# Prefetched mixing weights, layer weights in six pieces and half-image offset units in a four-layer convolution network

## The chip, the cores and the metric

The kernel runs on one core of one Trainium2 chip. The time is the device time of one launch in microseconds (us), the whole network on a batch of eight images. The core has a matrix engine (TensorE, PE in the rows; its weight loads are PEld), VectorE (DVE), ScalarE (ACT), GpSimd (POOL) and SyncE (SP), which mostly starts DMAs. ACT and POOL can start DMAs too. Each engine takes its own instructions in order. A stage of this kernel ends when all its engines and its last transfers are done, and the next one starts behind a barrier.

## The reference, cut to what matters

The input x is 8 x 32 x 128 x 128 in fp32. Four residual layers follow each other, each on a group norm of x:

```python
x = x + _L0_conv_ref(_gn(x), w1r, w1i, w2r, w2i, bias)      # spectral convolution
x = x + _L1_conv_ref(_gn(x), A, conv_w, conv_b, ...)        # graph convolution
x = x + _L2_conv_ref(_gn(x), ...)                           # deformable convolution
x = x + _L3_conv_ref(_gn(x), freq_weight)                   # 3x3 convolution

def _L0_conv_ref(x, w1r, w1i, w2r, w2i, bias):
    x_ft = jnp.fft.rfft2(x)
    out_lo = jnp.einsum('bixy,ioxy->boxy', x_ft[:, :, :M1H, :M2H], w1)
    out_hi = jnp.einsum('bixy,ioxy->boxy', x_ft[:, :, -M1H:, :M2H], w2)
    ...
    out = jnp.fft.irfft2(out_ft, s=(h, w))
    return out + bias

def offset_branch(x, dw_w, dw_b, bn_g, bn_b, pw_w, pw_b):    # in _L2, for x and for y
    h = conv2d(x, dw_w, dw_b, padding=1, groups=x.shape[1])
    h = jax.nn.relu(batchnorm(h, bn_g, bn_b))
    return conv2d(h, pw_w, pw_b, padding=0)
```

The change touches the mode mixing (the two `einsum`s: 32 input by 32 output channels for 64 x 32 modes), the products of small weights that layers 1 to 3 need, and the end of `offset_branch`: its norm, relu and 1x1 convolution to nine offsets an axis.

## The kernel before

The stages run one after another: `spectral_forward` (tile names `fw_`), `spectral_mix` (`mx_`), `spectral_inverse` (`iv_`), `load_weights` (`wt_`), `graph_conv` (`gc_`), `middle` (`md_`), `norm_coefficients` twice (`nx_`, `ny_`), `offsets` (`of_`), `deformable` (`df_`) and `closing` (`cl_`).

`spectral_forward` takes the images one by one. SP loads image n+2 (2.1 MB) when the row products of image n are done (semaphore `r_full`); DVE normalises, PE multiplies by the transform matrices, ACT empties into `F`. POOL has nothing to do there.

`spectral_mix` works in eight chunks of four mode rows. A chunk of weights `WT` is 2.1 MB, eight DMAs on SP, double-buffered; the loads start with this stage. POOL first zeroes and then fills the operand `FC`. A chunk is two of 16 results, each 64 small products on PE in one PSUM bank; DVE copies the bank out, and ACT stores it to `spec` in DRAM in eight DMAs with addresses from a register. On every engine this is a loop `Fori` whose body is two chunks.

`load_weights` loads some 24 small tensors, then does 75 products of small weights on PE (lines 1433 to 1442), and DVE turns them into the operands of the later stages (`Z`, `LP`, `LX`, `LY`, `L3`, `gl`, lines 1450 to 1479). Nothing else runs beside it.

`norm_coefficients` makes scale and shift of the two batch norms from the statistics that `middle` left; it runs once for x and once for y, ahead of the block of `offsets`.

`offsets` takes eight images in tiles of 512 columns, eight tiles to an image. SP loads the two branches (`of_hi`, 4.2 MB an image, two buffers), ACT applies norm and relu in place (line 1141). For each tile PE makes the offsets of both axes on 18 of every 32 rows of one bank (lines 1165 and 1167), ACT, POOL and DVE split them into three bf16 parts (lines 1151, 1174, 1188, 1192), and DVE clips them into `HE` (line 1185). At the end of an image SP stores `HE` to `edge` (eight DMAs of nine rows by 16 KB, 1.2 MB) and the parts to `offset` (four DMAs of 18 rows by three runs of 8 KB, 1.8 MB), all on its one queue, behind the load of a later image (lines 1111, 1119, 1124). ACT and DVE wait for these stores before they write a buffer again (`sent`).

## Time and profile before

| | us |
|---|---|
| median of 3 runs | 4106.99 (4104.31 to 4108.35) |
| profiled execution, its own time | 4101.67 |
| its span | 4100.0 |
| forward | 0 to 224 |
| mixing | 224 to 346.6 |
| inverse | 346.6 to 552.6 |
| layer weights | 552.6 to 598.5 |
| graph convolution and middle | 598.5 to 1379 |
| coefficients | 1379 to 1390 |
| offsets | 1390 to 1645 |
| deformable and closing | 1645 to 4100 |

PE is busy for 86% of the span, DVE 64%, ACT 55% and POOL 45%; but the average is made by the deformable stage, in which PE hardly ever rests. The stages that the change touches are all ahead of it, and read quite differently. A window row has, for a stretch, the busy time of each engine with the number of its instructions, then the granted clock of PE as a share of full speed (1.00 is 2.4 GHz, 0.50 is 1.2 GHz), the busy share of the 16 DMA engines (it can pass 1 where transfers overlap), and GB/s.

### The profile page before, as it was taken

Reading aid. Unit: us, or ns where it says so; the run is one execution under the profiler, and the core shown is the slowest. Engines: PE = TensorE matmul, PEld = TensorE weight load, DVE = VectorE, ACT = ScalarE, POOL = GpSimd, SP = SyncE. Lnnn points to the kernel's source line nnn. Section 1 sums busy time; section 2 is a strip of 40 time slices with the busy share of each in tenths; the row PEclk is TensorE's granted clock in tenths of the full one; section 3 lists DMA queues with packets and bytes.
Section 4 is the critical chain, followed back from the end, with each engine's and each line's share of the span. In section 5 each row is a group of like instructions: output and inputs, shape, how many; then the busy total and the mean of one; then the engine's idle time right before and its main releaser. Section 6 shows DMA issues by size and latency. Waiting matters only on the chain. (4 is left out here: it accounts for less than half of the span.)

```text
span 4100.0 us, 149507 instructions
## 1 busy us (share of the span) xinstructions
PE 3531.0 (86%) x64719; PEld 2196.5 (54%) x64719; DVE 2631.6 (64%) x4231; ACT 2252.8 (55%) x2886; POOL 1856.9 (45%) x1721
## 2 busy tenths in 40 slices
...
GB/s 106 62 173 154 190 93 208 167 225 181 229 198 206 160 254 196 58 39 86 52 68 62 61 75 61 37 90 49 72 59 57 77 58 42 86 53 49 99 245 188
DMA packets 399202, 473.99 MB, mean 116 GB/s; under 512 B 51384, under 2 KB 329656, under 8 KB 383964
## 3 DMA queue, kind: packets, MB, share of 16 engines
...
## 5 line engine op out<-in xcount | busy, mean ns | idle before, releaser
L1653 POOL TENSOR_SCALAR df_t<-df_t 128x1024 f32<-128x1024 f32 x1024 | 1065.7, 1041 | 893.3 <-ACT df_t L1707 893.2
L1707 ACT ACTIVATE df_t<-df_a 128x1024 f32<-128x1024 f32 x1024 | 1048.1, 1024 | 651.0 <-PE df_a L1798 651.0
L1727 DVE TENSOR_SCALAR df_t<-df_d 128x1024 f32<-128x1024 f32 x1024 | 1247.1, 1218 | 116.3 <-PE df_d L1798 115.9
L1850 PE MATMUL df_o<-df_t,df_zs 128*32 128x128 f32 x36864 | 1221.2, 276 | 0.7 <-DVE df_u L1745 0.7
L1850 PEld LDWEIGHTS df_o<-df_t,df_zs 128*32 128x32 f32 x36864 | 945.8, 110 | 321.8 <-issue 191.0
L1831 PE MATMUL df_z<-df_wz,df_x 32*128 32x288 f32 x4096 | 775.3, 454 | 6.1 <-POOL df_x L1673 5.8
L1713 ACT ACTIVATE df_zs<-df_z 128x576 f32<-128x576 f32 x1024 | 661.7, 646 | 7.6 <-PE df_z L1831 7.6
L1733 DVE TENSOR_SCALAR df_t<-df_s 128x512 f32<-128x512 f32 x512 | 353.9, 691 | 259.1 <-PE df_s L1798 258.8
L1798 PE MATMUL df_d<-df_ix,net_sel 7*128 7x512 bf16 (+1 forms) x2048 | 485.8, 380 | 0.0
L1798 PE MATMUL df_a<-df_ix,net_sel 7*128 7x512 bf16 (+1 forms) x2048 | 398.3, 386 | 0.6 <-DVE df_zt L1760 0.6
L1831 PEld LDWEIGHTS df_z<-df_wz,df_x 32*128 32x128 f32 x4096 | 307.6, 183 | 11.3 <-POOL df_x L1673 6.7
L1860 PE MATMUL df_o<-df_e,df_z 128*32 128x128 f32 x4096 | 206.0, 273 | 3.4 <-DMA df_z<-first 3.4
L1798 PEld LDWEIGHTS df_a<-df_ix,net_sel 7*128 7x128 bf16 (+1 forms) x2048 | 96.2, 91 | 205.0 <-issue 202.9
L1165 PE MATMUL of_f<-of_hi,early_PW 128*128 128x512 f32 x256 | 142.8, 685 | 57.9 <-DVE of_t_r L1188 39.8
L1798 PE MATMUL df_s<-df_ix,net_sel 10*128 10x512 bf16 x512 | 192.0, 375 | 0.0
L1377 PE MATMUL cl_c<-cl_s,net_L 128*32 128x512 f32 x768 | 171.8, 600 | 10.3 <-POOL cl_s L1258 10.3
L1058 PE MATMUL md_c<-md_s,early_LP 128*32 128x512 f32 x768 | 178.3, 592 | 0.0
L1058 PE MATMUL md_c<-md_s,early_LX 128*32 128x512 f32 x768 | 178.3, 592 | 0.0
L1058 PE MATMUL md_c<-md_n,early_LX 128*32 128x512 f32 x768 | 175.6, 592 | 0.0
L1058 PE MATMUL md_c<-md_n,early_LP 128*32 128x512 f32 x768 | 175.6, 592 | 0.0
L474 ACT ACTIVATE iv_z<-iv_z 128x512 f32<-128x512 f32 x32 | 19.1, 597 | 278.4 <-PE iv_z L433 278.4
L1377 PE MATMUL cl_c<-cl_n,net_L 128*32 128x512 f32 x768 | 171.5, 600 | 0.0
...
## 6 DMA issues: line engine op xcount, KB each, us to landing
...
```

What stands on the lines that cost most here:

```text
L1058: mm = pe.matmul(ps[fill % NB][32 * q:32 * q + 32, :], wt[kinds[m][0]][:, x, q, :], t[:, i:i + 4, x:x + W], start=(x == 0), stop=(x == 2))
L1165: pe.matmul(ps_f[n % NB][:], wt["PW"][:, m, :], HI[:, b % 2, m, 512 * c:512 * c + 512], start=(m == 0), stop=False)
L1377: mm = pe.matmul(ps[n % NB][32 * q:32 * q + 32, :], wt["L3"][:, x, q, :], t[:, d, i:i + 4, x:x + W], start=(x == 0), stop=(x == 2))
L1653: g.tensor_scalar(t, t, 1.0, 0.0, ALU.min, ALU.max).then_inc(clipped, 1)
L1707: act.activation(t, ps_a[:], ACT.Relu).then_inc(a_read, 1)
L1713: act.activation(Zs[:, n % 2, 2 * i:2 * i + 2, :], ps_z[:, :, 0:N9], ACT.Copy).then_inc(z_read, 1)
L1727: v.tensor_scalar(t, ps_d[:], 0.0, 1.0, ALU.max, ALU.min).then_inc(d_read, 1)
L1733: v.tensor_scalar(T[:, n % 2, 8], ps_s[:], 0.0, 1.0, ALU.max, ALU.min).then_inc(s_read, 1)
L1798: return pe.matmul(out, wt["sel"][r, taps.index(tap), :], ixv[r, :, P * j:P * j + P], start=True, stop=True)
L1831: mm = pe.matmul(ps_z[:, x, 0:N9], X[a][r, P * j:P * j + P], WZ[r, a, :], start=True, stop=True)
L1850: mm = pe.matmul(ps_o[32 * q:32 * q + 32, 0:P], Zs[:, n % 2, q, 32 * k:32 * k + 32], T[:, n % 2, slot(k), P * q:P * q + P], start=(start a ...
L1860: pe.matmul(ps_o[32 * q:32 * q + 32, 0:P], Z0[:, P * j + 32 * q:P * j + 32 * q + 32], E[:, P * j:P * j + P], start=False, stop=False)
```

## The change

Seven things are edited.

- Forward: POOL loads the first three chunks of mixing weights into three buffers (`NW = 3`), one when two, four and six images have their row products behind them.
- Mixing: the loops are written out, so PE has the code of 16 results instead of four. SP loads chunks 3 to 7, each when the chunk three before it is done. A result goes to `spec` in four DMAs of 128 runs of 512 bytes with fixed addresses instead of eight of 64; `spec` is laid out anew for it.
- The products of layer weights go into the mixing stage. Their loads stand first on ACT; PE does one of six pieces behind each of the chunks 1 to 6; DVE does a part behind result 5 and the rest behind the last result.
- The two norm coefficients are made inside the block of `offsets`, whose loads wait for none of them.
- `offsets` goes by units of half an image: five input buffers, three output buffers (a buffer is now half an image), five banks in place of four. The stores wait for the load of a later image no more.
- The two axes have 64 rows each of a bank (nine of every 16 in use), and PE makes them as two products of 64 columns.
- `edge` is stored by ACT (two of four quarters, four DMAs a unit) and by POOL (the other two, four DMAs); SP keeps `offset`, in eight DMAs a unit of nine rows by three runs of 4 KB.

```diff
+            @block.gpsimd
+            def _(g):
+                for n in range(NW):
+                    g.wait_ge(r_full, (2 * n + 2) * NR)
+                    load_modes(g, w, WT, w_first[n], n)
...
+NW, CH = 3, 4
+def load_modes(eng, w, WT, landed, n):
+    for q in range(4):
+        for x in range(2):
+            src = w[q].rearrange("c o (n x) y -> n c o (x y)", x=CH)
+            eng.dma_start(WT[32 * q:32 * q + 32, n % NW, 16 * x:16 * x + 16],
+                          src[n][:, 16 * x:16 * x + 16]).then_inc(landed, 16)
...
-                with sp.Fori(1, M1 // CH // 2) as i:
-                    for k in range(2):
-                        sp.wait_ge(full, (2 * i + k - 1) * (CH // 2))
-                        alone(sp, passed)
-                        load(2 * i + k, k)
+                for n in range(NW, NM):
+                    sp.wait_ge(full, HALF * (n - NW + 1))
+                    load_modes(sp, w, WT, w_in[n % NW], n)
...
-                with pe.Fori(0, M1 // CH // 2) as i:
-                    for k in range(2):
-                        pe.wait_ge(w_in[k], 128 * (i + 1))
-                        pe.wait_ge(f_in, 4 + 2 * (2 * i + k + 1))
-                        for j in range(CH // 2):
-                            n = (2 * i + k) * (CH // 2) + j
-                            pe.wait_ge(read, n + 1)
-                            alone(pe, passed)
-                            for y in range(M2 // 2):
-                                for g in range(4):
-                                    m = (2 * j + g // 2) * M2 + 16 * (g % 2) + y
-                                    mm = pe.matmul(ps[j % 2][32 * g:32 * g + 32, 32 * y:32 * y + 32], WT[:, k, :, m],
-                                                   FC[:, k, m].rearrange("p h f -> p (h f)"), start=True, stop=True)
-                            mm.then_inc(full, 1)
+                pe.wait_ge(zeroed, 4)
+                for n in range(NM):
+                    k = n % 2
+                    if n < NW:
+                        pe.wait_ge(w_first[n], 128)
+                    else:
+                        pe.wait_ge(w_in[n % NW], 128 * (n // NW))
+                    pe.wait_ge(f_in, 2 * (n + 1))
+                    for j in range(HALF):
+                        i = HALF * n + j
+                        if i >= 2:
+                            pe.wait_ge(read, i - 1)
+                        for y in range(M2 // 2):
+                            for g in range(4):
+                                m = (2 * j + g // 2) * M2 + 16 * (g % 2) + y
+                                mm = pe.matmul(ps[i % 2][32 * g:32 * g + 32, 32 * y:32 * y + 32], WT[:, n % NW, :, m],
+                                               FC[:, k, m].rearrange("p h f -> p (h f)"), start=True, stop=True)
+                        mm.then_inc(full, 1)
+                    if 1 <= n < NM - 1:
+                        weights_products(pe, made, n - 1)
+                    if n == NM - 2:
+                        weights_turn(pe, made)
...
+                for i in range(NP):
+                    v.wait_ge(full, i + 1)
+                    if i >= 2:
+                        v.wait_ge(sent[i % 2], 64 * (i // 2))
+                    v.tensor_copy(out[:, i % 2], ps[i % 2][:].rearrange("p (y x b) -> p x y b", x=4, b=B)).then_inc(read, 1)
+                    if i == 5:
+                        weights_parts(v, made)
+                    if i == NP - 1:
+                        weights_finish(v, made)
...
+                weights_loads(a, made)
+                for i in range(NP):
+                    a.wait_ge(read, i + 1)
+                    dst = spec[i].rearrange("(par o) (x kh f) -> par kh o x f", par=2, x=4, kh=2)
+                    for g in range(4):
+                        a.dma_start(dst[g // 2, g % 2], out[32 * g:32 * g + 32, i % 2].rearrange("o x y b -> o x (y b)")).then_inc(sent[i % 2], 16)
+                    if i == 5:
+                        weights_scalar(a, made)
...
-    NB = 4
+    NB, NI, NO = 5, 5, 3
+    NU, CU = 2 * B, NCH // 2
...
+        def store_edges(eng, u, groups, sent):
+            k, (b, e) = u % NO, divmod(u, 2)
+            eng.wait_ge(edged, CU * (u + 1))
+            for q in groups:
+                for a in range(2):
+                    p0 = 64 * (1 - a) + 16 * q
+                    eng.dma_start(edge[b, a, q][:, HALF * e:HALF * (e + 1)], HE[p0:p0 + K9, k]).then_inc(sent[k], 16)
...
+                def store(u):
+                    k, (b, e) = u % NO, divmod(u, 2)
+                    r = slice(HALF * e, HALF * (e + 1))
+                    sp.wait_ge(low, CU * (u + 1))
+                    sp.wait_ge(mid, CU * (u + 1))
+                    sp.wait_ge(high, CU * (u + 1))
                     for q in range(4):
-                        for a in range(2):
-                            r = 32 * q + K9 * (1 - a)
-                            sp.dma_start(edge[b, a, q], HE[r:r + K9, k]).then_inc(sent[k], 16)
-                    sp.wait_ge(low, NCH * (b + 1))
-                    sp.wait_ge(mid, NCH * (b + 1))
-                    sp.wait_ge(high, NCH * (b + 1))
-                    for q in range(4):
-                        sp.dma_start(off[b, :, :, q, :], parts[32 * q:32 * q + 2 * K9, k]).then_inc(sent[k], 16)
-                load(0)
-                load(1)
-                for b in range(B):
-                    if b + 2 < B:
-                        load(b + 2)
-                    store(b)
-                for k in range(2):
-                    sp.wait_ge(sent[k], 192 * (B // 2))
+                        for m in range(2):
+                            p0 = 64 * m + 16 * q
+                            sp.dma_start(off[b, K9 * m:K9 * (m + 1), :, q, r], parts[p0:p0 + K9, k]).then_inc(sent[k], 16)
+                for u in range(NI):
+                    load(u)
+                for u in range(NU):
+                    store(u)
+                    if u + NI < NU:
+                        load(u + NI)
...
+                coefficients_scalar(a, sems, cx)
+                coefficients_scalar(a, sems, cy)
+                a.wait_ge(sems.ready, 3)
...
+                    if u and c == 0:
+                        store_edges(a, u - 1, (2, 3), sent)
+                    if u + 2 < NU and c == 2:
+                        rectify(u + 2)
+                store_edges(a, NU - 1, (2, 3), sent)
...
-                        pe.matmul(ps_f[n % NB][:], wt["PW"][:, m, :], HI[:, b % 2, m, 512 * c:512 * c + 512],
-                                  start=(m == 0), stop=False)
-                    pe.matmul(ps_f[n % NB][:], wt["gl"][:], wt["gr"][:], start=False, stop=True).then_inc(full, 1)
+                        pe.matmul(ps_f[n % NB][64 * m:64 * m + 64, :], wt["PW"][:, m, :], HI[:, u % NI, m, 512 * c:512 * c + 512],
+                                  start=True, stop=False)
+                    for m in range(2):
+                        mm = pe.matmul(ps_f[n % NB][64 * m:64 * m + 64, :], wt["gl"][:, 64 * m:64 * m + 64], wt["gr"][:], start=False, stop=True)
+                    mm.then_inc(full, 1)
...
+                    if n % CU == CU - 1:
+                        store_edges(g, n // CU, (0, 1), soft)
+                for k in range(NO):
+                    g.wait_ge(soft[k], 64 * ((NU - k + NO - 1) // NO))
...
+def weights_products(pe, t, piece):
+    ps, fus = t.ps, t.fus
+    if piece == 0:
+        pe.wait_ge(t.m_in, 16 * len(t.multiplied))
+    if piece < 2:
+        for k in range(K9):
+            pe.matmul(ps[piece][:, 32 * k:32 * k + 32], t.dsc[:, piece, k, :], fus[:, 2 - piece, :], start=True, stop=True)
+    if piece == 2:
+        for x in range(3):
+            for p in range(4):
+                pe.matmul(ps[2][:, P * x + 32 * p:P * x + 32 * p + 32], t.cw[:, p, x, :], fus[:, 0, :], start=True, stop=True)
+        pe.matmul(ps[3][:, 0:1], t.fz[:].rearrange("m q o -> m (q o)"), t.cb[:], start=True, stop=True)
+    if piece > 2:
+        for o in range(11 * (piece - 3), min(11 * (piece - 2), C)):
+            mm = pe.matmul(ps[4][:, 9 * o:9 * o + 9], t.fT[:, o, :], t.cm[:], start=True, stop=True)
+    if piece == 5:
+        mm.then_inc(t.made, 1)
...
-        load_weights(nc, sems, d, wt)
...
-        norm_coefficients(nc, sems, "nx", 1, stx, P, wt["share"][:], wt["gbx"], cox)
-        norm_coefficients(nc, sems, "ny", 2, sty, P, wt["share"][:], wt["gby"], coy)
...
+                WT = s0.sb("w", [P, NW, C, CH * M2])
+                w_first = [s0.sem(f"w_first{k}") for k in range(NW)]
+                spectral_forward(nc, sems, x, d, F, w, WT, w_first)
+                spectral_mix(nc, sems, w, F, spec, WT, w_first, d, wt)
+            spectral_inverse(nc, sems, x, spec, d, d["l0_bias"], x1, gstat)
...
+            with Stage(nc, sems, "pre") as s1:
+                st1, stx, sty = (s1.sb(n, [P, B * NCH, 6]) for n in ("st1", "stx", "sty"))
+                cox, coy = (s1.sb(n, [P, 2]) for n in ("cox", "coy"))
+                graph_conv(nc, sems, x1, gstat, wt, d, y1, st1)
+                middle(nc, sems, y1, x1, st1, wt, d["pair"], GS, x2, xt, hx, hy, up, stx, sty)
+                offsets(nc, sems, hx, hy, stx, sty, cox, coy, wt, off, edge)```

The order of PE's instructions in the mixing stage before, from its loop's head to its end (`mx_m` is a bank, `mx_fc` and `mx_w` the operands; x64 are the products of one result):

```order
605 L314 ISA
606 L317 ISA
607 L320 ISA
608 L325 MATMUL mx_m<-mx_fc,mx_w 32x32 x64
609 L320 REGISTER_ALU
610 L325 MATMUL mx_m<-mx_fc,mx_w 32x32 x64
611 L317 ISA
612 L320 REGISTER_ALU
613 L325 MATMUL mx_m<-mx_fc,mx_w 32x32 x64
614 L320 REGISTER_ALU
615 L325 MATMUL mx_m<-mx_fc,mx_w 32x32 x64
617 L314 COMPARE_AND_BRANCH
```

and the same place after (`l_w` are the weights, `mx_p` the banks of the layer weights):

```order
604 L329 MATMUL mx_m<-mx_fc,l_w 32x32 x256
605 L1458 MATMUL mx_p<-mx_fus,mx_dsc 128x32 x9
606 L329 MATMUL mx_m<-mx_fc,l_w 32x32 x128
607 L1458 MATMUL mx_p<-mx_fus,mx_dsc 128x32 x9
608 L329 MATMUL mx_m<-mx_fc,l_w 32x32 x128
609 L1462 MATMUL mx_p<-mx_fus,mx_cw 128x32 x12
610 L1463 MATMUL mx_p<-mx_cb,mx_fz 128x1
611 L329 MATMUL mx_m<-mx_fc,l_w 32x32 x128
612 L1466 MATMUL mx_p<-mx_cm,mx_fT 128x9 x11
```

The loop of four results is gone, every product stands in the code by itself, and the pieces stand between chunks.

ACT's queue at the head of the mixing stage after (before, a loop of `spec` stores with register addresses stood here alone); between the first and the last row shown with `in_` stand 22 more such loads:

```order
76 L1446 DMA mx_dsc<-in_dsc 32x2304
...
96 L1448 DMA net_eye<-in_eye 128x128
97 L356 DMA spec<-mx_out 128x1x128 [waits mx_read]
98 L356 DMA spec<-mx_out 128x1x128 x3
99 L356 DMA spec<-mx_out 128x1x128 [waits mx_read]
100 L356 DMA spec<-mx_out 128x1x128 x3
```

The small loads come ahead of the first store, and a result has four stores.

SP's queue in the offset stage before, from the first store on (`of_hi` is the input, `of_he` and `of_parts` the outputs):

```order
313 L1119 DMA edge<-of_he 9x4096 [waits of_edged]
314 L1119 DMA edge<-of_he 9x4096 x7
315 L1124 DMA offset<-of_parts 54x1x4096 [waits of_high,of_mid,of_low]
316 L1124 DMA offset<-of_parts 54x1x4096 x3
317 L1111 DMA of_hi<-branch_x 128x2048 [waits of_full]
318 L1111 DMA of_hi<-branch_y 128x2048
319 L1111 DMA of_hi<-branch_x 128x2048
320 L1111 DMA of_hi<-branch_y 128x2048
```

and after, SP's first, then POOL's:

```order
294 L1126 DMA offset<-of_parts 27x1x2048 [waits of_high,of_mid,of_low]
295 L1126 DMA offset<-of_parts 27x1x2048 x7
296 L1115 DMA of_hi<-branch_x 128x2048 [waits of_full]
297 L1115 DMA of_hi<-branch_y 128x2048
```

```order
305 L1190 CAST of_parts<-of_t_r 128x512 [waits of_rest] x4
306 L1105 DMA edge<-of_he 9x2048 [waits of_edged]
307 L1105 DMA edge<-of_he 9x2048 x3
```

SP's queue loses the edge stores, and POOL's, in which only casts stood, takes four behind every fourth cast.

## Rows read from the trace of the kernel before

**Rows 1.** Windows: busy time of PE, PEld, DVE, ACT, POOL; clock, DMA share, GB/s.

```profile
262.00:325.00 63.00, 24.25 (x1503) 23.11 (x1495) 6.92 (x10) 0.00 (x0) 15.13 (x8) 0.53 1.05 198
325.00:346.60 21.60, 0.00 (x0) 0.00 (x0) 1.38 (x2) 0.00 (x0) 0.00 (x0) 0.50 0.17 43
561.00:588.30 27.30, 27.04 (x126) 26.95 (x126) 0.05 (x1) 0.52 (x1) 0.00 (x0) 0.50 0.00 1
```

**Rows 2.** Mixing: who waited for whom, with total, times, longest.

```profile
DVE mx_out L336 <- DMA spec<-mx_out: 77.7, 14, 9.8
```

**Rows 3.** ACT's stores: durations (ns min/median/max) by line, then the last 31 in time.

```profile
L348 ACTq DMA_DIRECT2D spec<-mx_out x128: 584/585/1487, 240.5 to 344.3; - x128
```

```profile
321.55 23.34 ACTq L348 DMA_DIRECT2D spec<-mx_out  x31
```

**Rows 4.** Mixing's first pass in time: start, us, engine, line, idle before, its end.

```profile
231.68 7.74 POOL L298 COPY mx_fc<-l_f 64x2048 f32<-64x2048 f32 x4
```

```profile
237.40 2.35 PE L325 MATMUL mx_m<-mx_fc,mx_w 128*32 128x32 f32 x145 [14.46 <-DMA mx_w<-in_w2i]
...
244.72 1.87 PE L325 MATMUL mx_m<-mx_fc,mx_w 128*32 128x32 f32 x111 [4.98 <-issue]
...
248.68 2.10 PE L325 MATMUL mx_m<-mx_fc,mx_w 128*32 128x32 f32 x127 [0.59 <-issue]
...
254.09 1.90 PE L325 MATMUL mx_m<-mx_fc,mx_w 128*32 128x32 f32 x114 [3.30 <-issue]
```

**Rows 5.** The layer-weight stage in time, DVE's end of it, and the next stage.

```profile
588.25 0.82 DVE L1450 COPY net_Z<-wt_p 128x288 f32<-128x288 f32 x2 [41.04 <-PE wt_p L1439]
...
591.59 0.28 DVE L1467 CAST early_gl<-wt_g 4x128 bf16<-4x128 f32 x1 [0.47 <-PE wt_g L1442]
...
595.83 2.41 DVE L1479 COPY net_L<-wt_p 32x96 f32<-32x96 f32 x12
598.49 5.06 SPq L661 DMA_DIRECT2D gc_gs<-gstat  x8
```

**Rows 6.** The forward stage in time: DVE before the mean of the last image.

```profile
193.05 0.17 DVE L162 COPY fw_mean<-fw_s 128x16 f32<-128x16 f32 x1 [9.30 <-PE fw_s L188]
```

**Rows 7.** Windows of the offset stage, columns as in rows 1.

```profile
1406.90:1612.00 205.10, 160.90 (x320) 54.37 (x320) 116.70 (x192) 93.47 (x94) 64.26 (x64) 0.87 0.67 231
1612.00:1640.50 28.50, 0.00 (x0) 0.00 (x0) 0.19 (x1) 0.00 (x0) 0.00 (x0) 0.50 0.50 120
```

```profile
1400.00:1405.00 5.00, 0.00 (x0) 0.00 (x0) 0.00 (x0) 2.26 (x2) 0.00 (x0) 0.50 1.01 421
...
1415.00:1420.00 5.00, 5.00 (x13) 1.62 (x11) 3.71 (x7) 2.48 (x3) 1.62 (x2) 1.00 0.00 0
1420.00:1425.00 5.00, 5.00 (x12) 1.84 (x13) 2.44 (x6) 3.84 (x5) 1.47 (x2) 1.00 0.00 0
...
1465.00:1470.00 5.00, 4.94 (x7) 1.75 (x8) 5.00 (x9) 0.11 (x1) 3.02 (x3) 0.54 0.55 228
...
1540.00:1545.00 5.00, 5.00 (x10) 1.77 (x10) 1.58 (x3) 0.37 (x1) 1.23 (x2) 0.87 0.97 333
...
1635.00:1640.00 5.00, 0.00 (x0) 0.00 (x0) 0.00 (x0) 0.00 (x0) 0.00 (x0) 0.50 0.46 98
```

**Rows 8.** The coefficients, the offset stage's start and the next stage, in time.

```profile
1379.35 1.89 DVE L559 BATCH_NORM_AGGREGATE nx_co_ag<-early_stx 128x2 f32<-128x384 f32 x1 [2.81 <-PEq L810]
...
1390.26 0.32 SPq L1111 DMA_DIRECT2D of_hi<-branch_x  x1
...
1406.87 3.78 PE L1165 MATMUL of_f<-of_hi,early_PW 128*128 128x512 f32 x4 [18.09 <-ACT of_hi L1141]
...
1413.23 0.38 PE L1167 MATMUL of_f<-early_gr,early_gl 4*128 4x512 bf16 x1
```

```profile
1645.57 13.71 DVE L1766 MEMSET df_ix<- 128x16384 bf16 x1 [33.38 <-issue]
```

**Rows 9.** Offset stage: who waited for whom.

```profile
ACT of_parts L1151 <- DMA offset<-of_parts: 43.2, 6, 13.0
```

387 lines of the change are left out of this document (164 added, 223 removed).

## Prediction

> **What bounds the kernel now.** I read the windows first, stage by stage, because the busy shares of the whole span are those of the deformable stage, which the change leaves alone. In three places ahead of it the core waits, and each has another cause.
>
> The mixing stage ends at 346.6. PE is busy for 24 of 63 us in it, and DMA is at 198 GB/s with a share over 1; the last 21.6 us have 43 GB/s and hardly any work [rows 1]. The waits say who is last: DVE stands 77.7 us for the `spec` stores [rows 2]. These come from ACT, which never pauses: 31 of them take 23.34 us, 0.75 each, so eight make 6.0 us a result and the 128 some 104 us [rows 3]. So ACT's issuing is the bound, and DMA is close behind while the weights load.
>
> The layer-weight stage is 45.9 us (552.6 to 598.5) of a chain with nothing beside it: loads, 27.0 us of PE [rows 1], 10 us of DVE [rows 5].
>
> The offset stage is a DMA stage. It starts with 11 us of coefficients (1379.4 to 1390.3) and 16.6 us until PE starts [rows 8]; then come 205 us at 231 GB/s and a tail of 28.5 us at 120, with a share of 0.50 [rows 7]. Loads alone run at 421 GB/s with a share of 1.01. Where stores run alone the share is 0.55, and 9/16 is 0.56: nine rows keep nine engines busy, at 228 GB/s. Mixed they make 333. There are 10 us and more in which nothing moves at all (1415 to 1425). PE, DVE, ACT and POOL are busy for 161, 117, 93 and 64 of the 205 us. ACT waits 43.2 us for `offset` stores [rows 9].
>
> **Forward: +2 us (0 to 8).** Three times POOL's weights (2.1 MB) move beside an image of 2.1 MB. At about 200 GB/s [rows 1] an image takes 10.5 us, and twice that beside as many bytes. DVE has its part done 9.30 us before it gets the mean [rows 6], so 1.2 us of each would show, 3.6 in all; none if SP's four DMAs, issued first, stay ahead; 8 if the image comes last. I take 2.
>
> **Mixing: -21.6 us (-33 to +3).** The start hardly moves: the weights are there, but POOL's zeroing and first two copies end at 231.68 + 3.87 = 235.5 [rows 4], against PE's start at 237.4. From there I sum two chains and take the later.
>
> PE: 16 results of 2.10 us [rows 4] are 33.6, the six pieces 27.0. A third term is not in the diff's intent. Every result is code of its own now. In the first pass of the old loop PE stood before new code for 4.98, 0.59 and 3.30 us, ended by "issue", with no semaphore waited for [rows 4]; later passes have none of it. The mean is 2.96. Behind a piece of 4 to 6 us the code has time to come, so 9 of the 15 later results pay it: 26.6. PE's end is then 235.5 + 33.6 + 27.0 + 26.6 = 322.7, or 296 with no such wait. Behind it DVE copies (0.7) and finishes the layer weights: 0.82 and 591.59 to 598.24, together 7.5 us [rows 5]. That is 331, or 304.
>
> DMA: five chunks and the stores of 14 results, 14.2 MB, move from 239.7 on. At 198 GB/s [rows 1] the last chunk is in at 311.4; two results, a copy and DVE's end add 12.4, which makes 324. At the 231 of rows 7 it would be 314.
>
> I take 325, between the chains and near the DMA sum. The low end is 314; the high end is 349, from nine code waits of the longest 4.98 us. ACT doesn't bind: the 24 small loads, at under 0.5 us, are issued by 236, before the first result (238); four stores make 3.0 us a result by instruction, or 6.0 if the twice as many runs are what costs, which ends at 336, inside the range. DVE's part behind result 5 is some 3 us beside waits. The mixing's granted clock is 0.53 before [rows 1], and I cost it at that level.
>
> **Layer weights: -45.9 us.** The stage goes whole; what stays of it (27.0 on PE, 7.5 on DVE) is already in the sum above. Ahead of it the inverse stage ends as before, and the graph stage's own loads start where the weights' loads did.
>
> **Offsets: -34 us (-11 to -60).** The loads leave at 1379.4 instead of 1390.3. Five units, 10.5 MB, take 25 us at 421 GB/s. The coefficients run beside them and end near 1390; two relus of 2 us and PE starts at about 1394 instead of 1406.9; the first stores go at about 1406. Left are 23.1 MB of loads at 333 GB/s, 69 us, 17.7 MB of stores at 228, 78 us, and the last two images' 5.9 MB at the tail's 120, 49 us: 196 us, so 1602 instead of 1640.5, a gain of 38. The same budget for the kernel before is 20 + 76 + 78 + 49 = 223 us for 240 us without the idle stretch, 8% short. With 8% added the end is 1618 and the gain 23. I take 34, nearer to the first, since the waits for buffers [rows 9] are what five and three buffers shorten. The bounds: only the 11 us of the head, or 60 where the last two images run at 228 too (25 us).
>
> The rest hides behind these 200 us. PE's products as two of 64 columns cost at most one short product more a tile (0.38 us [rows 8], 24 in all, on 161), or half as much as now if they run side by side. ACT has 93 us and 64 stores of 0.6 to 0.75, 142 in all; at the longest 1.49 of rows 3 it would be 189. POOL has 64 and 64 stores, 112 at 0.75; DVE 117. If DMA were free, ACT would be next. PE's wait on DVE has five banks to hide in. Behind POOL's wait for `edged` only its casts are queued, and DVE has clipped by then; behind ACT's stand copies that have three buffers.
>
> The Trainium skill (DMA: Bandwidth & Descriptors, "Why a DMA increments its semaphore by 16 and not by 1") says that a DMA from SP or ACT runs on the lowest-numbered k engines, k being the largest divisor up to 16, and one from GpSimd on k engines from a cursor that goes round. The share of 0.55 in rows 7 agrees for SP. By it the POOL half of `edge` would be spread over all sixteen, some 9 us less for the nine that bind; no row shows GpSimd's, and my sum leaves it out.
>
> **The sum.** +2 - 21.6 - 45.9 - 34 = -99.5 us. Against the profiled execution (4101.67) that is 4002; the median of the runs lies 5.3 above it, at 4106.99, so I predict 4007.
>
> **The rivals.**
> - Cold code binds the mixing. For it: the 4.98 us, and that DMA, which brings the code, is still full. Against it: the pieces give it time. The stage ends at about 343 instead of 325: 4025. Chance 0.15.
> - The offset stage gains more, since the last images' stores run at 228 GB/s or find other engines: an end near 1583, 4107 - 65.5 - 60 = 3981. For it: 0.55 of the engines work at 228 in one row and at 120 in another. Against it: the tail has nothing beside it and is slow all the same. Chance 0.15.
> - Other queues bring nothing. The same bytes go over the same nine engines, so only the head's 11 us are won: 4030. The skill's rule "Issuing engines are not separate DMA queues" (same page) says this of the two queues: they save the time to start a DMA. The share of 0.55 bears it out, but my sum needs no more from the queues; what I count is the idle stretch and the earlier start. Chance 0.10.
> - Slower: three queues that store at once push all stores to the slowest rate seen, 98 GB/s [rows 7]. 23.6 MB take 241 us; with 69 of loads from 1406 the stage ends at 1716, 76 later than before, against -65.5 elsewhere: 4117. It decides from 102 GB/s down. Chance 0.02.
> - Anything else 0.02, and the forecast 0.56.
>
> **Range and chances.** The range takes in the first two rivals and the third: 3968 to 4042. A measurement tells 0.2%, about 8 us, from no change. Faster by more 0.97, within 0.01, slower 0.02.
>
> **What would show it.** Forward: DVE's wait for the last mean still above zero, and the mixing starting by 232. Mixing: PE's idle before line 329 ended by "issue" (some 27 us in all), the last DMA of weights at about 311, DVE's end some 8 us behind the last copy, the inverse stage's first loads near 327. No layer-weight stage between inverse and graph. Offsets: PE starting near 1394 less what was won before, no window without traffic until the loads end, a share near 0.55 where stores are alone, the last stores at 120 GB/s again. I would be wrong if ACT's stores of `edge` held up the relus so that PE waits on ACT, if the code waits were gone, or if any stage behind the offsets changed its length.

## The result, and the profile after

The changed kernel takes 4051.89 us (median of 4 runs, 4049.62 to 4055.69) against 4106.99 in the table above; beside the runs of the kernel before on the same chip the ratio is 0.9865 (95% interval 0.9848 to 0.9882). It is faster, as forecast, but by 55 us where the sum had 99.5, and 4051.9 lies outside the range of 3968 to 4042. Its profiled execution has a span of 4049.9 us, 50.1 below that of before; the stages below add up to these 50.1. By stage, from the first instruction of one to that of the next:

| stage | before, us | after, us | difference | forecast |
|---|---|---|---|---|
| forward | 224.3 | 229.1 | +4.8 | +2 (0 to 8) |
| mixing | 122.4 | 114.4 | -8.0 | -21.6 (-33 to +3) |
| inverse | 206.0 | 215.0 | +9.0 | none |
| layer weights | 45.9 | gone | -45.9 | -45.9 |
| graph and middle | 780.8 | 779.5 | -1.3 | none |
| coefficients and offsets | 266.2 | 258.6 | -7.6 | -34 (-11 to -60) |
| deformable and closing | 2454.4 | 2453.3 | -1.1 | none |

**Forward.** The waits of the forward stage show DVE waiting for the image four times; before, it was once, for 12.6 us:

```profile
DVE fw_st L161 <- DMA fw_x<-in_x: 42.0, 4, 12.7
```

The longest is the first image, which nothing hides in either kernel. The other three are 9 to 11 us each, behind POOL's three prefetches.

**Mixing.** Windows of the changed kernel (columns as in rows 1), the first over PE's whole mixing, the second over DVE's end:

```profile
240.50:335.00 94.50, 61.34 (x2175) 59.40 (x2175) 14.48 (x27) 0.52 (x1) 26.49 (x14) 0.55 0.83 154
335.00:343.50 8.50, 0.24 (x18) 0.11 (x7) 7.93 (x42) 0.00 (x0) 0.00 (x0) 0.70 0.29 63
```

PE is busy for 61.3 of 94.5 us, the 33.6 + 27.0 of the forecast; 33.2 us are idle. The waits say what for:

```profile
DVE mx_out L343 <- PE mx_m L329: 113.8, 16, 36.0
...
PE mx_m L329 <- issue: 30.8, 10, 5.9
...
PE mx_p L1458 <- issue: 2.4, 1, 2.4
```

DVE, which waited 77.7 us for stores [rows 2], waits for PE now, and PE for "issue" (30.8 + 2.4 = 33.2): no semaphore, no DMA of weights. In time (the four rows that answer to the PE rows of rows 4):

```profile
240.50 2.45 PE L329 MATMUL mx_m<-mx_fc,l_w 128*32 128x32 f32 x148 [12.73 <-POOL mx_fc L310]
244.63 2.12 PE L329 MATMUL mx_m<-mx_fc,l_w 128*32 128x32 f32 x128 [1.69 <-issue]
248.52 2.12 PE L329 MATMUL mx_m<-mx_fc,l_w 128*32 128x32 f32 x128 [1.77 <-issue]
255.27 1.84 PE L329 MATMUL mx_m<-mx_fc,l_w 128*32 128x32 f32 x108 [4.63 <-issue]
```

ACT's stores are half as many and no longer than those of rows 3:

```profile
L356 ACTq DMA_DIRECT2D spec<-mx_out x64: 577/622/1593, 243.4 to 339.4; - x64
```

**Inverse.** One group of eight loads is issued in 5.98 us where the others take 3.7 to 4.7, and PE waits 15.55 us behind it where 8 to 9 is usual (9.16 at this place before). SP and PE in time:

```profile
433.25 5.98 SPq L403 DMA_DIRECT2D iv_g<-spec  x8
439.42 5.57 SPq L407 DMA_DIRECT2D iv_x<-in_x  x8
```

```profile
454.67 0.43 PE L442 MATMUL iv_z<-iv_er,iv_g 128*32 128x128 f32 x1 [15.55 <-DMA iv_x<-in_x]
```

**Offsets.** The start is as forecast: loads leave with the stage, and PE starts 14.4 us later instead of 27.5 [rows 8].

```profile
1338.00 0.32 SPq L1115 DMA_DIRECT2D of_hi<-branch_x  x1
```

```profile
1352.44 1.98 PE L1177 MATMUL of_f<-of_hi,early_PW 128*64 128x512 f32 x4 [5.38 <-ACT of_hi L1148]
```

What follows is not. The windows are, in order, the loads alone, all the rest, the first stores, a piece of the middle and the tail.

```profile
1338.00:1352.40 14.40, 2.35 (x8) 2.01 (x8) 6.57 (x20) 4.49 (x5) 0.00 (x0) 0.50 0.94 377
1352.40:1592.00 239.60, 140.64 (x384) 25.42 (x384) 118.68 (x192) 94.89 (x94) 91.95 (x128) 0.59 0.66 216
1368.00:1383.00 15.00, 11.96 (x52) 2.56 (x50) 11.85 (x21) 11.40 (x11) 9.64 (x14) 0.93 0.46 113
1443.00:1458.00 15.00, 9.59 (x24) 1.69 (x24) 7.29 (x12) 8.20 (x9) 5.61 (x8) 0.57 0.70 246
1563.00:1578.00 15.00, 0.00 (x0) 0.00 (x0) 7.10 (x11) 1.57 (x3) 6.14 (x10) 0.50 0.51 136
```

There is no stretch without traffic any more, and still the rate over the rest is 216 GB/s where rows 7 had 231. No engine is busy for more than 141 of the 240 us. The first edge store is issued at 1365.8 and the last stores land at about 1592: 23.6 MB in 226 us, 104 GB/s. In the kernel before it was 1430.6 to 1640.5, 112 GB/s. So the stores begin earlier in the stage than before and end nearly as late in it.

The 228 GB/s that the prediction took for stores alone [rows 7, 1465 to 1470] are not stores alone. An earlier window, then SP and ACT in time, all in the kernel before:

```profile
1440.00:1445.00 5.00, 4.85 (x12) 1.62 (x11) 0.33 (x1) 4.93 (x4) 0.00 (x0) 1.00 0.54 169
```

```profile
1452.48 2.42 SPq L1111 DMA_DIRECT2D of_hi<-branch_y  x1
1454.94 7.80 SPq L1119 DMA_DIRECT2D edge<-of_he  x8
1467.38 8.18 SPq L1124 DMA_DIRECT2D offset<-of_parts  x4
```

```profile
1473.24 2.09 ACT L1141 ACTIVATE of_hi<-of_hi,early_cox 128x2048 f32<-128x2048 f32 x1 [8.13 <-DMA of_hi<-branch_y]
```

SP issued the last load of an image at 1452.48, and ACT waited until 1473.24 for it to land. So at 1465 to 1470 loads still moved beside the `edge` stores, on only 0.55 of the engines. In the window at 1440 the loads had landed and the next went out at 1444.88: the `edge` stores alone made 169 GB/s at the same share.

### The profile page after: what moved, and what is told of

Same layout as the page of the kernel before. It is cut to its first block and busy times, and to the rows that moved or that the text cites. A ratio compares the mean times of both kernels' runs of the same rounds, so it can differ in the third digit from the quotient of the medians.

```text
span 4049.9 us, 149251 instructions
## 1 busy us (share of the span) xinstructions
PE 3509.1 (87%) x64783; PEld 2167.6 (54%) x64783; DVE 2636.9 (65%) x4232; ACT 2255.7 (56%) x2886; POOL 1902.2 (47%) x1808
## 5 line engine op out<-in xcount | busy, mean ns | idle before, releaser
L1177 PE MATMUL of_f<-of_hi,early_PW 128*64 128x512 f32 x256 | 111.9, 968 | 74.3 <-DVE of_t_r L1211 68.8
L1047 PE MATMUL md_c<-md_ts,early_LY 128*32 128x512 f32 x768 | 169.7, 593 | 0.0
```

Of the source, the lines that this page charges most:

```text
L1047: mm = pe.matmul(ps[fill % NB][32 * q:32 * q + 32, :], wt[kinds[m][0]][:, x, q, :], t[:, i:i + 4, x:x + W], start=(x == 0), stop=(x == 2))
L1177: pe.matmul(ps_f[n % NB][64 * m:64 * m + 64, :], wt["PW"][:, m, :], HI[:, u % NI, m, 512 * c:512 * c + 512], start=True, stop=False)
```

## The experiments

Each is the changed kernel with one edit unless it says otherwise. "Stage" is its profile's length of the stage.

| run | median, us | mixing | inverse | offsets |
|---|---|---|---|---|
| changed kernel | 4051.9 | 114.4 | 215.0 | 258.6 |
| mx_half | 4030.2 | 90.7 | 214.7 | 255.6 |
| mx_noload | 4026.3 | 87.3 | 216.5 | 257.9 |
| fw_late | 4068.1 | 130.4 | 217.9 | 259.6 |
| mx_oldspec | 4056.5 | 119.2 | 215.8 | 257.4 |
| iv_shift | 4049.0 | 113.9 | 216.9 | 257.5 |
| sh_pool | 4054.1 | 114.6 | 215.4 | 260.0 |
| sh_act | 4051.6 | 118.2 | 211.6 | 256.4 |
| sh_dve | 4051.3 | 112.1 | 216.9 | 255.8 |
| sh_pe | 4054.0 | 121.3 | 207.7 | 256.5 |
| of_rev | 4050.2 | 113.6 | 214.9 | 259.3 |
| of_pool | 4031.8 | 113.2 | 212.5 | 243.4 |
| of_pad | 4066.8 | 113.4 | 215.1 | 272.1 |
| of_stride | 4027.7 | 113.8 | 212.2 | 234.1 |
| of_wide | 3991.3 | 112.5 | 212.2 | 195.3 |
| of_rows16 | 4080.4 | 113.7 | 214.7 | 284.5 |
| of_rows32 | 4020.6 | 114.8 | 216.8 | 224.9 |
| of_rows64 | 4022.1 | 114.0 | 216.4 | 223.0 |
| best | 3987.4 | 106.5 | 210.8 | 198.3 |

The four runs sh_* have one time each.

### What holds PE in the mixing

```diff
-                        for y in range(M2 // 2):
+                        for y in range(0, M2 // 2, 2):
...
-                                mm = pe.matmul(ps[i % 2][32 * g:32 * g + 32, 32 * y:32 * y + 32], WT[:, n % NW, :, m],
-                                               FC[:, k, m].rearrange("p h f -> p (h f)"), start=True, stop=True)
+                                mm = pe.matmul(ps[i % 2][32 * g:32 * g + 32, 32 * y:32 * y + 64], WT[:, n % NW, :, m],
+                                               FC[:, k, m:m + 2].rearrange("p m h f -> p (m h f)"), start=True, stop=True)
```

> The changed kernel with half as many product instructions in the mixing: each product takes 64 columns instead of 32, so 32 products make a result instead of 64; the second mode of a pair gets the weights of the first, so the spectral part of the output is another one, while PE's columns, the weights moved and the stores stay. In the changed kernel PE's mixing runs from 240.5 to 335.0 us (94.5 us) though 16 results of 2.1 us and the pieces of 27 make 61. Theory C (code of its own for every result is fetched at a rate, one block of 16 KB about every 4.7 us, and PE stands until it is there): the code of the results is halved, some 8 blocks less, so PE's mixing gets shorter by 25 to 38 us, to the bound that comes next (weights, stores), the stage ends at 315 to 322 and the time is 4025 to 4032. Rival D (the DMA queues are behind the stalls, the weights or the stores): the bytes are the same, so the stage ends within 4 us of 343.5 and the time is 4048 to 4054. Rival P (PE's own issuing of products is slow): 64 columns cost nearly what two of 32 do, a gain of at most 5 us.

Measured: mixing 90.7 us, 4030.16 (4025.53 to 4034.9), ratio 0.9814 (0.9787 to 0.9841). The stage is 23.7 us shorter with the same columns, weights and stores. Its waits, and a window over nearly all of PE's mixing:

```profile
DVE mx_out L343 <- DMA spec<-mx_out: 49.5, 11, 7.1
...
PE mx_m L329 <- DVE mx_out L343: 13.7, 5, 4.2
...
PE mx_m L329 <- issue: 3.1, 3, 1.6
PE mx_p L1458 <- issue: 1.4, 1, 1.4
```

```profile
238.60:310.00 71.40, 52.68 (x1151) 49.24 (x1151) 12.76 (x28) 0.52 (x1) 26.46 (x14) 0.57 1.06 202
```

PE's waits for "issue" fall from 33.2 to 4.5 us, while the DMA engines are busier than before (share 1.06 where the changed kernel has 0.83). That speaks for theory C and against rival D. PE's busy time falls too, from 61.3 to 52.7 us, more than the 5 us that rival P allows for the fewer products. Against the two stand 13.7 us in which PE waits for DVE, and DVE for the `spec` stores of rows 2: they are the next bound, which is why the gain is just below theory C's.

```diff
-                for n in range(NW, NM):
-                    sp.wait_ge(full, HALF * (n - NW + 1))
-                    load_modes(sp, w, WT, w_in[n % NW], n)
...
-                    else:
-                        pe.wait_ge(w_in[n % NW], 128 * (n // NW))
```

> The changed kernel without the loads of mixing chunks 3 to 7 (10.5 MB left out; PE takes the three prefetched chunks again, so the spectral part of the output is another one). Theory C in its first form (the code fetch has its own pace): PE's stalls ended by issue stay as they are, PE's mixing stays within 6 us of 94.5 us and the stage ends within 6 us of 343.5: time 4045 to 4056. Theory C2 (a code block waits behind weight packets at the DMA engines, so fetching is slow because the engines are full): the stalls shrink by half or more, PE's mixing takes 65 to 80 us and the stage ends at 314 to 330: time 4022 to 4038. Rival D (weights land late): the same shrinking, but then the stalls in the changed kernel would be ended by a DMA, and none is.

Measured: mixing 87.3 us, 4026.33 (4023.79 to 4031.13), ratio 0.9801 (0.9774 to 0.9828). The code is whole here and still PE stands less:

```profile
PE mx_m L320 <- issue: 12.0, 8, 1.9
...
PE mx_p L1449 <- issue: 1.0, 1, 1.0
```

```profile
240.30:310.00 69.70, 54.60 (x2175) 52.83 (x2175) 16.50 (x33) 0.52 (x1) 26.49 (x14) 0.69 0.28 60
```

PE waits 13.0 us for "issue" instead of 33.2, the longest 1.9 instead of 5.9: 20 of the 27 us. The other 7 are PE's products, 54.6 us busy instead of 61.3 at a granted clock of 0.69 instead of 0.55. With mx_half this is form C2: the waits go when there is less code, and shrink when there is less other traffic. The trace records the code as packets on a queue of their own, 17 of 16 KB in the 94.5 us of the changed kernel's mixing. A packet itself takes 0.9 to 1.8 us there and 0.9 to 1.5 without the loads, so the loads make it start late rather than run long; that it stands behind their packets is argued from this, no row shows it. The Trainium skill (Runtime: NRT & Kernel Launch, "Instruction fetch mechanics") says that crossing a 16 KiB block of code costs little and is mostly hidden. Here, beside DMA engines at a share of 0.83, it was not: PE stood for 33 of 94.5 us.

```diff
-                for n in range(NW):
-                    g.wait_ge(r_full, (2 * n + 2) * NR)
-                    load_modes(g, w, WT, w_first[n], n)
...
+                for n in range(NW):
+                    load_modes(sp, w, WT, w_first[n], n)
                 for n in range(NW, NM):
```

> The changed kernel without the prefetch: SP issues the first three chunks of mixing weights at the head of the mixing stage instead of POOL in the forward stage. It tells what the forward stage pays for the prefetch and what the mixing gets from it. Forward: 229.1, 227.2, 228.9, 226.1 and 226.3 us in the five profiles with the prefetch, 224.3 before; without it 224.0 to 224.8. Mixing: theory C2 (PE's code waits behind weight packets and that paces the stage): PE starts at the same 11 to 13 us into the stage as in the kernel before (13.2), and the same fetches then meet three more chunks (6.3 MB, 32 us at the 198 GB/s of the stage before) on the way, so the stage is 8 to 20 us longer than its 114: time 4055 to 4068. Rival K (the stage is bound by code alone, weights are in its shadow): the stage grows by at most 4 us and the forward stage's 2 to 5 us come back: time 4048 to 4054.

Measured: forward 224.0, mixing 130.4, 4068.08 (4062.29 to 4068.75), ratio 0.9901 (0.9884 to 0.9917). The prefetch costs the forward stage 2 to 5 us and saves the mixing 16. PE now also waits for the weights themselves:

```profile
PE mx_m L325 <- DMA l_w<-in_w2i: 23.3, 2, 21.2
```

### What makes the inverse stage longer

```diff
+                for _ in range(100):
+                    alone(sp, sems.passed)
```

This stands behind SP's last load of the mixing stage.

> The changed kernel with 100 semaphore instructions more on SP behind its last load of the mixing stage, where SP has nothing else to do; all that follows on SP stands 100 instructions further on in its code. In the changed kernel, and in all four kernels run on it so far, the inverse stage takes 212 to 217 us instead of 206, with one group of eight loads of iv_g issued in 5.7 to 6.0 us instead of 3.9 and PE waiting 15.6 to 16.0 us behind it instead of 8 to 9. Theory F (SP's own code arrives late at that place, and which loads it hits is set by where they stand in the code): the long group moves or goes, and the stage takes 204 to 210 us if it falls where nothing waits: time 4042 to 4048. Rival G (the new layout of spec makes iv_g slower, or the store of x collides for another reason): the long group stays where it is and the stage keeps 212 to 217 us: time 4048 to 4056.

Measured: inverse 216.9, the long group still at its place with 5.61 us; 4049.01 (4043.23 to 4054.65). Theory F falls.

```diff
-                    dst = spec[i].rearrange("(par o) (x kh f) -> par kh o x f", par=2, x=4, kh=2)
+                    dst = spec[i].rearrange("(par hl o) (r kh f) -> par kh o hl r f", par=2, hl=2, r=2, kh=2)
...
-    spec = dram("spec", (M1 // 2, 2 * C, 4 * M2 * B))
+    spec = dram("spec", (M1 // 2, 4 * C, 2 * M2 * B))
```

> The changed kernel with the old layout of spec: eight stores of 64 runs a result in place of four of 128, and the inverse stage reads it as before. Theory G (the new layout is what makes the inverse stage 215 us instead of 206, since moving SP's code by 100 instructions changed nothing: 216.9): the inverse stage is back at 205 to 208 us; the mixing, which waits for PE's code and not for ACT, stays within 4 us of 114: time 4040 to 4048. Rival W (something else of the change, such as the tiles' places in SBUF or DRAM, makes it): the inverse stage stays at 212 to 217 us: time 4048 to 4057. If ACT's eight issues of 0.75 us a result (6.0) matter after all, the mixing is 3 to 10 us longer.

Measured: inverse 215.8, so the layout isn't it; mixing 119.2; 4056.47 (4052.24 to 4058.63). The four stores in place of eight are worth 4.8 us of the mixing by this one profile; the changed kernel and those named of_, whose mixing is the same, take 112.5 to 114.8.

Then the other engines' code, with the same two lines on POOL, PE and ACT at the end of the mixing stage and on DVE at its head.

> The changed kernel with 100 semaphore instructions more on POOL at the end of the mixing stage, where it has nothing else to do, so that all later code of POOL stands 100 instructions further on. In all profiles with the change a block of code of 16 KB arrives 92 to 97 us into the inverse stage and takes 1.75 to 2.4 us, at the time of the long group of iv_g issues; in the kernel before it comes at 94.2 us and takes 1.06. Theory O (the block is POOL's and its place in POOL's code makes the collision): the block comes at another time or is short, the long group goes and the stage takes 204 to 209 us. Otherwise the stage stays at 212 to 218 us with the block at 92 to 97.

> The same with 100 semaphore instructions on PE behind its last product of the mixing stage. Theory P (the block is PE's, whose code grew by the products of twelve more results ahead of the inverse stage): the block at 92 to 97 us into the inverse stage moves or is short, PE's wait of 15.6 us goes and the stage takes 204 to 209 us. Otherwise 212 to 218 us with the block where it was. The mixing stage grows by at most 3 us.

> The same with 100 semaphore instructions on ACT behind its last store of the mixing stage. Theory A (the block is ACT's, whose loads of layer weights and written out stores moved its code): the block moves or is short and the stage takes 204 to 209 us. Otherwise 212 to 218 us with the block at 92 to 97 us. The mixing stage keeps its length within 4 us.

> The same with 100 semaphore instructions on DVE at the head of the mixing stage, where it waits for the first result. Theory V (the block is DVE's, whose layer-weight part moved ahead of the inverse stage): the block moves or is short and the stage takes 204 to 209 us. Otherwise 212 to 218 us with the block at 92 to 97 us; if none of the four moves it, no engine's code position is the cause and the cause stays open.

Measured: inverse 215.4 (POOL), 207.7 (PE), 211.6 (ACT), 216.9 (DVE). With PE's code moved, the long group and the long wait are gone, here SP and PE in time:

```profile
440.01 3.85 SPq L405 DMA_DIRECT2D iv_g<-spec  x8
444.05 5.76 SPq L409 DMA_DIRECT2D iv_x<-in_x  x8
```

```profile
455.00 0.42 PE L444 MATMUL iv_z<-iv_er,iv_g 128*32 128x128 f32 x1 [9.20 <-DMA iv_x<-in_x]
```

The block of code that took 1.75 to 2.4 us at 92 to 97 us into the stage comes at 88.7 here and takes 1.06, and the other three keep it at 92.6 to 94.6 with 1.84 to 2.20 (with POOL's code moved the delay falls on the loads of x behind the group, 7.1 us, and PE waits 14.6). The mixing grew by 7 us from the same 100 instructions (3 were expected), so the run as a whole gains nothing.

How much is noise shows in the nine kernels whose code is the same up to the end of this stage (the changed one and those named of_): their inverse stage takes 212.2 to 216.8 us. Over all kernels, PE's wait at this place is short in three, 9.16 before the change, 9.20 in sh_pe and 8.08 in `best` below, and these have the three shortest inverse stages: 206.0, 207.7 and 210.8. In the 17 others it is 14.2 to 16.4 us and the stage 211.6 to 217.9. The only two changed kernels that lose the wait are the two with PE's code moved. So theory P holds for the wait, 6.4 of the 9 us: the place of PE's code sets when the inverse stage fetches a block, and in the changed kernel that fell on a group of loads. Where the rest of the 9 us comes from is open.

### What bounds the offset stage

```diff
                     k, (b, e) = u % NI, divmod(u, 2)
+                    b = B - 1 - b
```

The same line stands in both stores.

> The changed kernel, but the offset stage takes the images from the last to the first; loads, stores and work are the same and go to the same addresses, in another order. In the changed kernel the last 5.9 MB of stores move at 110 to 125 GB/s with a DMA share of 0.48, and so do the first ones at 1370 to 1380 (111 GB/s, 0.47), where in one window of the kernel before stores alone made 228. Theory T (the slow rate belongs to stores with nothing beside them, at any address): the last 50 us are at 100 to 130 GB/s again, the stage keeps its length of 258.6 us within 4. Rival A (the slow rate belongs to the addresses of the last two images): the slow stretch moves to the front, where loads run beside it, and the stage is 15 to 25 us shorter: time 4027 to 4037.

Measured: offsets 259.3 where kernels with the stage unchanged take 255.6 to 260.0, the tail slow again (106 and 134 GB/s); 4050.18 (4047.74 to 4051.26). The slow rate isn't the addresses'.

```diff
-                    if u and c == 0:
-                        store_edges(a, u - 1, (2, 3), sent)
...
+                    store_edges(g, u, range(4), soft)
...
+                            g.dma_start(off[b, K9 * m:K9 * (m + 1), :, q, r], parts[p0:p0 + K9, k]).then_inc(soft[k], 16)
```

> The changed kernel with all stores of the offset stage (edge and offset, 12 DMAs a unit) issued by POOL; SP keeps the loads, ACT issues none. Theory N (the nine engines that stores of nine rows from SP and ACT fall on carry nine sixteenths more than the others and bind the stage, while GpSimd's are spread over all): where stores run alone the share rises above 0.65 and the rate above 150 GB/s, the stage is 30 to 70 us shorter than its 258.6 us, bounded by POOL's 61 us of casts and 192 issues of 0.51 us (159 us) and PE's 148: time 3982 to 4022. Rival Q (engines are picked alike from any queue, the number of rows sets it): the share alone stays at 0.48 to 0.55, the stage keeps its length within 10 us. Rival S (POOL becomes the bound, since its casts queue behind stores that wait for the other engines): DVE waits for POOL's casts and the stage gets longer by 5 to 30 us.

Measured: offsets 243.4, 4031.76 (4027.87 to 4039.11), ratio 0.9818 (0.979 to 0.9846). Stores alone:

```profile
1512.00:1542.00 30.00, 12.08 (x38) 2.20 (x36) 16.92 (x27) 4.34 (x8) 28.35 (x48) 0.67 0.55 125
```

Half of each theory: the loads, no longer behind stores on SP, run at 251 to 302 GB/s with stores beside them in windows of 15 us from 1377 to 1482, and gain the 15 us; but the stores alone are as slow as ever, 125 GB/s with the share at 0.55. POOL is busy for 28.35 of 30 us, so it is near its own bound here, and the run doesn't tell whether its DMAs could have spread further.

Now the shape of a store. First 16 rows in place of nine, then eight rows 16 apart.

```diff
-                    eng.dma_start(edge[b, a, q][:, HALF * e:HALF * (e + 1)], HE[p0:p0 + K9, k]).then_inc(sent[k], 16)
+                    eng.dma_start(edge[b, a, q][:, HALF * e:HALF * (e + 1)], HE[p0:p0 + 16, k]).then_inc(sent[k], 16)
```

> The changed kernel with the stores of the offset stage 16 rows high instead of nine (the seven rows between are stored too, into tensors padded to 16 rows; the later stage reads the same nine): the same DMAs on the same queues, 42 MB of stores instead of 23.6. So far: stores alone make 100 to 136 GB/s at a share of 0.43 to 0.53 in the changed kernel, in the first units and in the last, at any address, and alike when POOL starts them all; a whole image (2.95 MB of stores, 4.2 MB of loads) takes 30 us. Theory E (rows set the engines: nine rows, nine of sixteen engines, each at half its pace when stores are alone): 16 rows put all sixteen to work, so stores alone show a share near 1 and at least twice 120 GB/s; 75.5 MB at 330 to 420 GB/s are 180 to 229 us from the loads' start, and the stage takes 200 to 245 us instead of 258.6: time 3993 to 4038. Rival R (stores from few partitions are bound by their bytes, 120 GB/s whatever the engines): 42 MB take 350 us and the stage 380: time 4170.

```diff
+                    for x in range(K9):
+                        dst = off[b, x].rearrange("t m q p -> (m q) t p")
+                        sp.dma_start(dst[:, :, r], parts[x:P:16, k]).then_inc(sent[k], 16)
```

> The changed kernel with the same bytes stored in the offset stage, but a DMA takes eight rows 16 partitions apart (one tap of both axes and all four quarters) instead of nine neighbours: nine DMAs of offset a unit on SP, four of edge on ACT, five on POOL. Theory L (the half pace of stores alone, packets of 8 KB in 0.65 us instead of 0.31, comes from engines that read neighbouring partitions at one time): the packets are back at 0.31 us, stores alone make about 200 GB/s at a share of 0.50, the last 5.9 MB take 28 us instead of 50, and the stage gets 20 to 45 us shorter: time 4007 to 4032. Rival H (the half pace is on DRAM's side or of stores in general): packets stay at about 0.6 us, eight engines make at most 110 GB/s, and the stage is 0 to 25 us longer: time 4052 to 4077.

Measured: of_pad 272.1 us and 4066.76 (4057.85 to 4072.72); of_stride 234.1 us and 4027.72 (4024.77 to 4039.86), ratio 0.9816 (0.9797 to 0.9835). Their stores alone, of_pad's first, then of_stride's:

```profile
1577.00:1592.00 15.00, 0.00 (x0) 0.00 (x0) 7.10 (x11) 1.57 (x3) 4.89 (x7) 0.50 0.91 200
```

```profile
1542.00:1557.00 15.00, 0.00 (x0) 0.00 (x0) 6.68 (x11) 0.53 (x2) 5.65 (x8) 0.50 0.57 145
```

Sixteen rows put all engines to work (share 0.91), but at 200 / (16 x 0.91) = 14 GB/s each, where loads have 421 / 16 = 26; the extra bytes eat the gain, and the stage is 13.5 us longer than with nine, beyond what theory E had. Rival R's 380 us did not come either. So rows set the share, and something else halves the pace. Eight rows far apart are faster with eight engines than nine neighbours with nine: the stage is 24.5 us shorter, as theory L had it. But stores alone make 145 GB/s where theory L had 200, so spreading the rows this way gives back only a part.

```diff
+            dst = edge[b].rearrange("m q x p -> (m q x) p")
+            eng.dma_start(dst[:, HALF * e:HALF * (e + 1)], HE[:, k]).then_inc(sent[k], 16)
...
+                    sp.dma_start(off[b].rearrange("m q x t p -> (m q x) t p")[:, :, r], parts[:, k]).then_inc(sent[k], 16)
```

> The changed kernel with the 42 MB of padded stores again, but a unit's offset rows go in one DMA of 128 rows by three runs of 4 KB (on SP) and its edge rows in one of 128 rows by 8 KB (on ACT), into tensors laid out in the order of the partitions; the later stage reads the same rows from them. With 16 rows a DMA the same bytes took the stage to 272.1 us, at 197 to 200 GB/s and a share of 0.9 where stores were alone, so every engine worked, at half its pace; eight rows 16 partitions apart made 143 GB/s at 0.57. Theory L (the half pace is that of engines which read a few neighbouring partitions together; DMAs over all partitions spread them): packets of 8 KB back at 0.31 us, stores alone at 330 to 420 GB/s, 75.5 MB in 180 to 229 us from the loads' start, the stage at 190 to 235 us: time 3983 to 4028. Rival H (the half pace comes from DRAM's side whenever stores are alone): 200 GB/s again and the stage at 262 to 280 us: time 4055 to 4073.

Measured: 195.3 us; 3991.28 (3982.75 to 3992.87), ratio 0.9708 (0.9687 to 0.9729). Loads and stores together in its middle:

```profile
1444.00:1504.00 60.00, 45.16 (x132) 8.33 (x128) 37.17 (x62) 34.02 (x33) 20.51 (x21) 0.69 1.01 422
```

422 GB/s at a share of 1.01, the pace of rows 7's loads alone. Stores alone, near its end, make as much:

```profile
1519.00:1525.00 6.00, 0.00 (x0) 0.00 (x0) 1.84 (x3) 0.00 (x0) 1.61 (x1) 0.50 1.02 412
```

It stores 42 MB where the changed kernel stores 23.6, and is 63 us faster. By the packet records a packet of 8 KB takes 0.31 us at the median and 0.36 at most in its tail; in the changed kernel's tail it is 0.31 to 1.67, and in that of before 0.64 at the median. Three more runs have of_wide's layout and queues and cut its DMAs:

```diff
-            eng.dma_start(dst[:, HALF * e:HALF * (e + 1)], HE[:, k]).then_inc(sent[k], 16)
+            for p in range(0, P, 16):
+                eng.dma_start(dst[p:p + 16, HALF * e:HALF * (e + 1)], HE[p:p + 16, k]).then_inc(sent[k], 16)
```

> The kernel of of_wide with each of its DMAs of 128 rows cut into eight of 16 rows; bytes, layout in DRAM and queues (SP and ACT) stay. Theory L (rows: a DMA of few neighbouring partitions makes its engines read the same few at one time): stores alone at 190 to 210 GB/s again, the stage at 262 to 282 us, time 4055 to 4078. Rival H2 (the layout in DRAM did it): 400 GB/s and more, the stage within 6 us of 195.3, time 3985 to 3998. ACT's eight issues a unit instead of one can cost at most 112 x 0.6 = 67 us of ACT's time, which has 195 - 99 to spare.

> The same with four DMAs of 32 rows. Theory L: between the two, the engines read 32 neighbouring partitions: twice the rate of 16 rows if the partitions at work set it, that is the full 400, or no gain if only DMAs over all partitions are free of it; the stage between 195 and 272 us. Rival H2: 192 to 201 us.

> The same with two DMAs of 64 rows. Theory L: at least 380 GB/s mixed, the stage at 193 to 215 us, time 3984 to 4008. Rival H2: 192 to 201 us, which this run alone can't tell from it; with of_rows16 and of_rows32 it gives the rate against the rows.

Measured: of_rows16 284.5 us and 4080.43 (4074.63 to 4084.73), of_rows32 224.9 and 4020.58 (4016.13 to 4025.03), of_rows64 223.0 and 4022.12 (4019.72 to 4024.53), against 195.3 us with 128 rows. Stores alone in of_rows16, of_rows32 and of_rows64, 15 us each:

```profile
1590.00:1605.00 15.00, 0.00 (x0) 0.00 (x0) 7.09 (x11) 1.57 (x3) 3.02 (x3) 0.50 0.74 149
```

```profile
1540.00:1555.00 15.00, 0.00 (x0) 0.00 (x0) 7.79 (x13) 1.57 (x3) 4.03 (x4) 0.50 0.93 246
```

```profile
1540.00:1555.00 15.00, 0.00 (x0) 0.00 (x0) 8.53 (x14) 1.58 (x3) 4.15 (x5) 0.60 1.01 286
```

Rival H2 falls: layout and queues are of_wide's, and only the rows of a DMA, with them the number of DMAs, differ. It isn't the issuing of more DMAs alone: in of_rows16's window a packet of 8 KB takes 0.52 us at the median, where of_wide's take 0.31 to 0.36. The rate goes with the rows of one DMA, but the stage is hardly shorter with 64 rows than with 32, which theory L as I put it (at least 380 GB/s) did not have. With 16 rows the stage is also 12 us longer than of_pad's, which has the same rows on three queues and in another layout, so these count too, only less. The Trainium skill has the rule that orders all of them (SBUF — State Buffer, "Door 1: The DMA port swizzle (why `[64,N]` ≈ `[32,N]`)"): the rate depends on how many of 16 memory ports the partitions reach, four neighbours share one, partition p + 32 has the same port as p, and p + 64 another. By it nine neighbours reach three ports, 16 reach four, 32 and 64 both reach eight, and 128 all sixteen. These runs agree in order, stores alone each time: 101 to 136 GB/s with nine rows, 149 to 200 with 16, 246 with 32, 286 with 64 and 412 with 128. No run counts ports, so the ports as the cause stay argued.

### A faster version

The kernel of of_wide with the 100 instructions at the head of PE's code in the forward stage.

> The kernel of of_wide (stores of 128 rows) with 100 semaphore instructions more at the head of PE's code in the forward stage, where PE waits for its first image. Theory P (in the inverse stage it is the place of PE's code that counts): the inverse stage takes 205 to 210 us as in sh_pe (207.7) in place of the 212.2 of of_wide, at no cost elsewhere: forward 226 to 229, mixing 112 to 115, offsets 193 to 198, time 3978 to 3987 against 3991.3. Rival M (the code of the mixing moves too, by the same 100 instructions, and its stalls are placed anew): the mixing takes 118 to 122 us as in sh_pe, and the time is 3986 to 3994.

Measured: 3987.36 (3981.87 to 3997.02), ratio 0.9709 (0.9689 to 0.973): no different from of_wide's 0.9708. Forward is 232.8, mixing 106.5, inverse 210.8. Neither theory has the mixing right, and theory P has the inverse stage 0.8 us too short and the forward stage 4 too short; the parts moved by up to 6 us in both directions and cancelled. Both kernels beat the changed one by 60 us and more, by the shape of the stores.

## Why the prediction was wrong, step by step

- **Layer weights, -45.9:** right. The stage is gone, and DVE's end of it takes 7.4 us in the mixing where 7.5 was forecast.
- **Forward, +2:** the mechanism was right, inside its range, and mis-sized; it measured +4.8 (2 to 5 in the other profiles with the prefetch). The 3.6 us worked out was closer than the value taken.
- **Mixing, -21.6:** it measured -8.0, inside this stage's own range, with two misses. The term of 26.6 us for code, 9 results by 2.96 from the first pass in rows 4, measured 33.2. A first pass of four results says what one block costs, not what sixteen in a row cost beside full DMA engines. And the text sums two chains "and take the later", which was PE's at 331, then takes 325, between them. With 331, the 4.8 of the forward stage and the 6.6 of code, the end is 342; it was 343.5. This is nearly the rival "Cold code binds the mixing" (343).
- **Inverse, none:** the step "Ahead of it the inverse stage ends as before" failed, by 9 us. Code was costed only in the stage that the diff edits; the place of PE's code in the next loop moved with it, and that shows in 6.4 of the 9 us.
- **Offsets, -34:** the largest miss, 26 us. The head was right: the first PE product came 13.1 us earlier in the stage. The failed step is "17.7 MB of stores at 228" with "the last two images' 5.9 MB at the tail's 120". The first rate rests on the reading "Where stores run alone the share is 0.55 [...] at 228 GB/s", and there it failed: loads were still landing in that window. From the first store to the last the stores made 104 GB/s after the change and 112 before, and where they were alone 101 to 136, so that an earlier start only stretched them. That it is the shape of the stores and not their start which sets the length, of_wide shows with 195.3 us. One thing was overlooked: the change also cut the `offset` stores from 18 rows a DMA to nine. No run has the old ones in the new stage, so what that alone cost is open. The check by the same budget on the kernel before, 8% short, should have warned: it fitted nearly, with a wrong rate for the stores in it. The rival "Other queues bring nothing" (4030) had the size of this stage within 4 us. Its reason, the same nine engines, is only half of it: in of_pad all sixteen worked, at half the pace, and gained nothing. The question asked about the tail (0.55 of the engines at 228 in one row, 120 in another) was the right one; it was given to a rival and not followed.
- **Chances:** faster was right. The range missed since mixing, inverse and offsets all came out on the same side, and its high end held only one rival at a time.
